# Moving work across the start of an attention core, and one PSUM bank per mode in a mode loop

### Which function is being tuned?

```python
def rmsnorm(x, scale, eps=1e-08):
    norm = jnp.sqrt(jnp.sum(x * x, axis=-1, keepdims=True)) / x.shape[-1] ** 0.5
    return scale * (x / (norm + eps))
...
xx = jnp.concatenate([jnp.zeros_like(h[:, :1]), h[:, :-1]], axis=1)
xq = h * tm_q + xx * (1 - tm_q)          # xk, xv_, xg in the same way
q, k, v = xq @ Wq.T, xk @ Wk.T, xv_ @ Wv.T
g = jax.nn.sigmoid(xg @ Wg.T)
q, k = jnp.exp(rmsnorm(q, rms_scale)), jnp.exp(rmsnorm(k, rms_scale))
lam = jnp.exp(-jnp.exp(time_decay)).reshape(Hh, Dd)
# for every token t:
A = lam[None, :, :, None] * A + kt[..., None] * vt[..., None, :]
z = lam[None] * z + kt
St = jnp.einsum('bhi,bhij->bhj', qt, A)
Zt = jnp.einsum('bhi,bhi->bh', qt, z)
...
att = (S / Zs[..., None]).reshape(Bx, Tx, Cx)
att = g * att @ Wo.T
```

```python
rec = 1.0 / (g[:, :, None] - Lam[:, None, :])
def cau(v):
    return jnp.einsum('hn,hln->hl', v, rec)
k00, k01, k10, k11 = cau(a0 * b0), cau(a0 * b1), cau(a1 * b0), cau(a1 * b1)
```

### Which lines change?

In attention, the products of the near pairs of distance 2 and 3, the sums of the weights, their reciprocal, its spreading over the channels and the multiplication into the gate move from the end of `operands` into `core` (steps 2 to 6, the gate behind step 7). The next batch's key projection moves out of `core` step 0 to the end of `operands`, ahead of the query projection, and has banks 0 and 1. The squares of q and k go to the buffers of `xm`, so that `z` and `qz` have buffers of their own. The squares' sums, root transposes and exponentials of the next batch come one step earlier; the transposition of its tokens comes earlier too. In the mode loop, four modes have four banks and four pairs of semaphores in place of two. The diff is cut: at most one line around a changed one is shown, and hunks that only rename or move a helper are left out.

```diff
@@ -481,12 +481,13 @@
         q, kk = m.sb("q", [P, SEQ]), m.sb("k", [P, SEQ])
-        sq = [m.sb(f"sq{j}", [P, SEQ]) for j in range(2)]
-        z, qz = sq
+        sq = xm[0:2]
+        z, qz = m.sb("z", [P, SEQ]), m.sb("qz", [P, SEQ])
 
         tmp = xm[3][:, 0:n_near(1)]
+        tmp2, tmp3 = hs[:, 1:1 + n_near(2)], hs[:, 1 + n_near(2):1 + n_near(1)]
         v = m.sb("v", [P, TILES, P])
...
@@ -515,7 +516,7 @@
         RB = (6, 7, 6, 7)
-        PROJ = (4, 5, 6, 7)
+        PROJ = ((4, 5), (0, 1))
         with nc.Block() as block:
@@ -586,9 +587,9 @@
                         c = slice(HALF * j, HALF * j + HALF)
-                        act.wait_ge(S["proj"], 4 * b + 2 * a + j + 1)
-                        nc.scalar.copy((q, kk)[a][:, c], PS[:, PROJ[2 * a + j], :])
-                        nc.scalar.activation(sq[a][:, c], PS[:, PROJ[2 * a + j], :], ACT.Square).then_inc(S["projc"], 1)
+                        act.wait_ge(S["proj"], 4 * b + 2 * (1 - a) + j + 1)
+                        nc.scalar.copy((q, kk)[a][:, c], PS[:, PROJ[a][j], :])
+                        nc.scalar.activation(sq[a][:, c], PS[:, PROJ[a][j], :], ACT.Square).then_inc(S["projc"], 1)
 
@@ -619,6 +620,7 @@
                         keep_turned(b + 1)
+                        keep_proj(b + 1, 1, False)
                         keep_proj(b + 1, 0, False)
@@ -638,16 +640,12 @@
                         if not last:
-                            if k_ == 0:
-                                keep_proj(b + 1, 1, False)
                             if k_ == 1:
                                 residual(b + 1)
-                            if k_ == 6:
-                                exponential(b + 1, 0)
-                            if k_ == 7:
-                                exponential(b + 1, 1)
+                            if k_ in (5, 6):
+                                exponential(b + 1, k_ - 5)
 
...
@@ -686,13 +684,14 @@
 
-                def project(b, a):
-                    pe.wait_ge(S["mix"], 4 * b + a + 1)
-                    for j in range(2):
-                        if a == 0:
-                            pe.wait_ge(S["hs"], 2 * b + j + 1)
-                        mm(PS[:, PROJ[2 * a + j], :], k[("Wq", "Wk")[a]][:, :], xm[a][:, HALF * j:HALF * j + HALF],
-                           start=True, stop=True).then_inc(S["proj"], 1)
+                def project(b):
+                    for a in (1, 0):
+                        pe.wait_ge(S["mix"], 4 * b + 2 - a)
+                        for j in range(2):
+                            if a == 0:
+                                pe.wait_ge(S["hs"], 2 * b + j + 1)
+                            mm(PS[:, PROJ[a][j], :], k[("Wq", "Wk")[a]][:, :], xm[a][:, HALF * j:HALF * j + HALF],
+                               start=True, stop=True).then_inc(S["proj"], 1)
 
@@ -731,6 +730,8 @@
                             pe.wait_ge(S["qn"], 4 * b + 4)
+                            if not first:
+                                pe.wait_ge(S["rg"], b)
                         elif not first:
@@ -749,6 +750,8 @@
                     ins.then_inc(S["kt"], 1)
+                    if not last:
+                        turn(b + 1, False)
 
@@ -764,26 +767,29 @@
                     ins.then_inc(S["u"], 1)
+                    pe.wait_ge(S["nearc"], 3 * b + 2)
                     if not last:
-                        turn(b + 1, False)
-                    pe.wait_ge(S["nearc"], 3 * b + 1)
-                    pe.wait_ge(S["qz"], b + 1)
+                        project(b + 1)
+
+                def last_pairs(b):
+                    pe.wait_ge(S["near23"], b + 1)
                     mm(PS[:, 6, :], heads[:, :], near[2], start=True, stop=True)
 
-                    pe.wait_ge(S["nearc"], 3 * b + 2)
+                def weight_sums(b):
+                    pe.wait_ge(S["nearc"], 3 * b + 3)
                     for t in range(TILES):
-                        ins = mm(PS[:, 0, HEADS * t:HEADS * t + HEADS], qz[:, P * t:P * t + P], pick[:, :], start=True, stop=True, skip_group_check=True)
+                        ins = mm(PS[:, 6, HEADS * t:HEADS * t + HEADS], qz[:, P * t:P * t + P], pick[:, :], start=True, stop=True, skip_group_check=True)
                     ins.then_inc(S["Zs"], 1)
+
+                def spread_sums(b, last):
+                    pe.wait_ge(S["rz"], b + 1)
                     if not last:
-                        project(b + 1, 0)
-
-                    pe.wait_ge(S["rz"], b + 1)
-                    pe.wait_ge(S["um"], b + 1)
+                        pe.wait_ge(S["qn"], 4 * b + 8)
                     for t in range(TILES):
                             n = HEADS * t + h
-                            ins = mm(PS[DH * h:DH * h + DH, 2 + t // 4, P * (t % 4):P * (t % 4) + P], rz[:, n:n + 1].broadcast_to([P, DH]),
+                            ins = mm(PS[DH * h:DH * h + DH, 6 + t // 4, P * (t % 4):P * (t % 4) + P], rz[:, n:n + 1].broadcast_to([P, DH]),
                                      k["ident"][:, :], start=True, stop=True, skip_group_check=True)
@@ -818,14 +824,16 @@
                             elif k_ == 0 and name == "B":
-                                pe.wait_ge(S["rg"], b + 1)
+                                pe.wait_ge(S["um"], b + 1)
+                            elif k_ == 0 and not last:
+                                pe.wait_ge(S["projc"], 4 * b + 6)
                             scores(k_, hs_, "score" + name)
                                 if not last:
-                                    pe.wait_ge(S["projc"], 4 * b + 6)
+                                    pe.wait_ge(S["projc"], 4 * b + 8)
                                 else:
@@ -833,23 +841,26 @@
                             values(k_ - 1)
-                        if not last:
-                            if k_ == 0:
-                                pe.wait_ge(S["nearc"], 3 * b + 3)
-                                project(b + 1, 1)
-                            if k_ == 2:
-                                squares(b + 1)
-                            if k_ == 5:
-                                roots(b + 1, 0)
-                            if k_ == 6:
-                                roots(b + 1, 1)
+                        if k_ == 1 and not last:
+                            squares(b + 1)
+                        if k_ == 2:
+                            if not last:
+                                pe.wait_ge(S["ssv"], b + 2)
+                            last_pairs(b)
+                        if k_ == 3:
+                            weight_sums(b)
+                        if k_ == 4:
+                            pe.wait_ge(S["rz"], b + 1)
+                        if k_ in (4, 5) and not last:
+                            roots(b + 1, k_ - 4)
+                        if k_ == 6:
+                            spread_sums(b, last)
                     pe.wait_ge(S["maskA"], KS // 2 * (b + 1))
                 turn(0, True)
-                project(0, 0)
-                project(0, 1)
+                project(0)
                 squares(0)
@@ -905,21 +916,25 @@
 
+
                 def operands(b, first, last):
-                    st = Steps(dve, S["dveO"], b, 10)
+                    st = Steps(dve, S["dveO"], b, 8)
                     dve.wait_ge(S["exp"], 2 * b + 2)
                         finish(b - 1)
                     pair(1).then_inc(S["near1"], 1)
                     pair(2)
-                    pair(3).then_inc(S["qz"], 1)
+                    pair(3).then_inc(S["near23"], 1)
                     for l, h in enumerate(LEVELS):
...
@@ -946,25 +958,26 @@
                         dve.wait_ge(S["diff"], b + 2)
+                        mixed(b + 1, 1)
                         mixed(b + 1, 0)
-                        mixed(b + 1, 1)
-                    dve.wait_ge(S["Zs"], b + 1)
-                    nc.vector.reciprocal(rz[:, :], PS[:, 0, 0:TILES * HEADS]).then_inc(S["rz"], 1)
+                    st.close()
+
+                def last_near(st, b):
                     dve.wait_ge(S["nearp"], 3 * b + 3)
-                    tmp2, tmp3 = tmp[:, 0:n_near(2)], tmp[:, n_near(2):n_near(1)]
                     TT(cut(2, tmp2), cut(2, PS[:, 6, :]), earlier(2), ALU.mult)
 
+                def gate(b):
                     dve.wait_ge(S["rzb"], b + 1)
                     dve.wait_ge(S["gsb"], b + 1)
-                    STT(out=rg[:, :], in0=rg[:, :], scalar=1.0, in1=two_banks(2), op0=ALU.add, op1=ALU.mult).then_inc(S["rg"], 1)
-                    st.close()
+                    STT(out=rg[:, :], in0=rg[:, :], scalar=1.0, in1=two_banks(6), op0=ALU.add, op1=ALU.mult).then_inc(S["rg"], 1)
 
                     stm = Steps(dve, S["dveM"], b + 1, 1)
+                    stc = Steps(dve, S["dveC"], b, 2)
                     for k_ in range(KS):
@@ -973,18 +986,25 @@
                                see[:, P * lo:P * hi].unsqueeze(1).broadcast_to([P, h1 - h0, (hi - lo) * P]), ALU.mult).then_inc(S["mask" + name], 1)
```

(66 more changed lines are left out.)

### What does the profiler show before the change?

The page is one execution under the profiler, slowest core; times in us unless marked ns, Lnnn a source line. Parts: engine busy times, 40 slices in busy tenths (PEclk is TensorE's granted clock), DMA queues, the critical chain, the costliest instruction groups (busy, mean ns, idle before and its releaser), DMA issues. The chain is left out here.

```text
span 1752.3 us, 26364 instructions
## 1 busy us (share of the span) xinstructions
PE 1346.3 (77%) x9481; PEld 1053.3 (60%) x9481; DVE 1067.6 (61%) x2370; ACT 619.0 (35%) x1187; POOL 451.8 (26%) x300
## 2 busy tenths in 40 slices
PE   5547988988988879996466668977738988967886
PEld 3425765766766656762466656765537877853443
DVE  3828658758757743446776677557244578653543
ACT  2544544444445324433567732322200100013342
POOL 0014414414514400000000007888721223300110
PEclk9958889889889879997555557978858999987998
DMA  3000000000000001113000002433551000000011
GB/s 126 1 13 1 1 1 0 0 0 0 0 0 0 0 1 36 31 42 100 10 0 0 0 1 67 68 53 62 149 120 62 0 1 1 0 0 12 25 30 30
DMA packets 59993, 45.78 MB, mean 26 GB/s; under 512 B 13639, under 2 KB 54426, under 8 KB 58906
## 3 DMA queue, kind: packets, MB, share of 16 engines
q1 hardware_dynamic: 48644, 36.27, 6.8%
q0 software_dynamic: 11264, 8.66, 3.7%
q10 hardware_dynamic: 22, 0.01, 0.0%
HBM read 27.88 MB, written 17.04 MB: 26 GB/s over the span
## 5 line engine op out<-in xcount | busy, mean ns | idle before, releaser
L1511 POOL DMA_INDIRECT ex_sel<-rows,moe_lists x64 | 76.7, 1199 | 466.5 <-DVE moe_lists L1547 447.2
L1309 PE MATMUL banks<-moe_W,all_LM 128*128 (+1 forms) x512 | 117.2, 424 | 59.8 <-DVE all_HX L1413 56.7
L1309 PEld LDWEIGHTS banks<-moe_W,all_LM 128*128 128x128 f32 x512 | 112.3, 332 | 61.1 <-issue 58.0
L2328 PE MATMUL banks<-sc_YF,sc_inv 128*128 128x256 f32 x448 | 104.4, 398 | 24.3 <-POOL sc_YF L2371 24.3
L1451 POOL DMA_INDIRECT acc<-moe_y,moe_lists x64 | 108.2, 1691 | 29.7 <-issue 18.6
L974 DVE TENSOR_TENSOR at_pm<-banks,at_see 128x768 f32<-128x768 f32 x64 | 58.3, 953 | 92.0 <-PE banks L796 92.0
L2328 PEld LDWEIGHTS banks<-sc_YF,sc_inv 128*128 128x128 f32 x448 | 89.7, 201 | 39.0 <-issue 18.2
L796 PE MATMUL banks<-at_qc,at_kc 32*128 32x128 f32 x1280 | 95.1, 340 | 12.9 <-DVE at_rg L963 7.0
L633 ACT COPY at_pm<-banks 32x128 f32<-32x128 f32 (+1 forms) x192 | 56.4, 294 | 126.7 <-PE banks L796 124.8
L796 PEld LDWEIGHTS banks<-at_qc,at_kc 32*128 32x128 f32 x1280 | 77.7, 229 | 35.4 <-issue 14.1
L2361 ACT COPY all_HX<-banks 128x512 f32<-128x512 f32 x32 | 18.8, 586 | 213.1 <-PE banks L2328 141.9
(11 more groups left out here) (505 smaller groups left out, 3316.3 us busy)
## 6 DMA issues: line engine op xcount, KB each, us to landing
tok_tok<-in_x SPq DMA_DIRECT2D x4, 1024.0 KB, 7.8
acc<-all_HX SPq DMA_DIRECT2D x16, 256.0 KB, 2.3
rows<-rl_xn SPq DMA_DIRECT2D x16, 256.0 KB, 2.4
ex_W<-in_L_ffn_W SPq DMA_DIRECT2D x16, 256.0 KB
out<-ff_yo SPq DMA_DIRECT2D x16, 256.0 KB, 2.3
all_LM<-in_c_fwd SPq DMA_DIRECT2D x1, 2816.0 KB, 10.7
sc_inv<-in_c_inv SPq DMA_DIRECT2D x1, 2816.0 KB, 10.2
ex_sel<-rows,moe_lists POOLq DMA_INDIRECT x64, 2.9
```

The costliest lines, as they stand in the source:

```text
L1309: ins = nc.tensor.matmul(ps[u % 2][:, q, :], R[u][:, P * q:P * q + P], W2[:, i * 4 + u, :, :].rearrange("p a b -> p (a b)"), start=True, s ...
L1511: nc.gpsimd.indirect_dma_start(sel[e % 2][:, c, :], None, rows, bass.IndirectOffsetOnAxis(ap=lists[:, e, c:c + 1], axis=0)).then_inc(s_gat ...
L2328: ins = nc.tensor.matmul(pz[j % 4][:, W_ * h:W_ * h + W_], inv[:, at[c, h] + mat, :], YF[:, c, src, :], start=(n == 0), stop=(n == 2 * len ...
```

### What were the times without the change?

| what | value |
| --- | --- |
| time, median of 3 | 1751.47 us (1750.94 to 1755.11) |
| the profiled execution: its time, its span | 1754.1 us, 1752.3 us |
| busy, share of the span | PE 77%, DVE 61%, ACT 35%, POOL 26% |
| one attention batch (290 to 355 us) | 65 us: PE busy 56.37, DVE 46.99, ACT 30.13, POOL 23.01; granted clock 0.87 |
| products of near pairs of distance 2 and 3 on PE, one batch | 1.12 us and 0.59 us |
| one pass of the mode loop | 904.40 to 915.92 us |
| mode loop (852 to 1034 us) | 182 us: PE busy 125.01, DVE 129.85, ACT 125.16; granted clock 0.50 |

### What was expected?

Attention was taken as two serial phases, bound by VectorE before the core and TensorE in it; the mode loop by its cycle from sums to products. 1751.5 + 38 - 18 gave about 1771 us; predicted 1770, range 1738 to 1794.

### What happened to the run time?

New time over old: 1.015, so slower.

The changed kernel took 1779.26 us (median; 1769.18 to 1788.58), the kernel before 1751.22 us: a ratio of 1.015, 95% interval 1.0106 to 1.0194. It is slower by 28 us in the medians, 26 by the ratio, and its runs lie 19 us apart where those of before lie 4 us apart.

What follows compares the result with a forecast made beforehand.

Steps and rivals of the forecast that it cites:

- attention at +38 us: Attention, seven batches: the prediction put the change at about +40 us, allowed +20 to +55, and entered +38 in its sum.
- the mode loop at -18 us: Mode loop, 16 passes: a bank per mode starts the sums about 1.15 us earlier each pass, gaining 18 us.
- The forecast's list of what enters the core: Attention core: pair products (1.12 + 0.59 us), weight sums (1.84) and spreading (2.34) enter, 5.9 us; gate adds 1.2 before the scan.
- The attention term, +6 us per batch: One attention batch: -2.0 core start, +5.9 TensorE work, +1.2 gate, +1.0 wait, making +6 us.
- The start of the core: Attention, second score step: about 2 us earlier, not 6, as both projections must first be made and copied out on ScalarE.
- The wait ahead of the weight sums: Attention core: TensorE's weight sums wait perhaps 1 us per batch for VectorE.
- The way in which it could have ended faster: Attention: fewer TensorE gaps mean less low clock, the added 6 us vanish, about 1733 us; chance of faster 0.27.
- That the clock would stay at its low level: Mode loop: TensorE's clock was expected to stay at 0.50 of full.

### Why was the prediction right?

The forecast was 1770 us, 1738 to 1794, slower with a chance of 0.63. Measured: 1779 us. The direction held, and so did both terms of the sum: attention at +38 us, for which the runs show 43 us, and the mode loop at -18 us, for which they show 17 us. Several items within the attention term were wrong, some too high and some too low, and it is in part luck that they made each other good.

**The main cause of the slowdown: TensorE's work that had been free was put where TensorE sets the pace.** A batch of attention is a phase in which VectorE works almost without a gap, from its running sum `z` (the scan) to the mixed tokens of the next batch, followed by the core, in which TensorE does. The products of the near pairs of distance 2 and 3 and the weight sums (2.1 and 1.95 us on TensorE in a quick batch) ran under VectorE's state chain before and run in the core now, with a wait for VectorE of 2.12 us between them. With these two put back ahead of the projections, and VectorE's share with them, the kernel took 1752.4 us in place of 1779.3 us: 27 us of the 43 us that the attention part costs. The forecast's list of what enters the core was right: products, sums, spreading (2.4 us) and the gate's 1.2 us behind the last masks, measured as 1.05 us between masks and scan.

**The 43 us.** With the mode loop's part alone the kernel took 1736.2 us, with both parts 1779.3 us (45 us by the ratios to the kernel before, 0.9894 and 1.015). 27 us of that come back with products and sums put back. With VectorE's scaling made one step earlier the medians fall by another 8 us, on the changed kernel (1771.5 us) and on the one with products and sums put back (1744.2 us); in both pairs the intervals overlap, so this share is less certain. The last 8 us, of the spreading, the gate and the rearranged start, were not separated.

**The attention term, +6 us per batch, was right in size (42 us over seven batches in the traces), not in its make-up.** A quick batch is only 3.6 us longer than before (68.3 against 64.7 us): 2.7 us less at the core's start and 3.0 us less in VectorE's phase, 8.2 us more in the core and 1.1 us more between last masks and scan. Seven times 3.6 us is 25 us. Three batches at a lower clock add 13.6 us and the first one, in which VectorE's phase did not shrink, 3.6 us.
- The start of the core was said to be 2 us shorter; it is 2.7 us shorter (12.43 to 9.73 us). That the time saved there would be 2 and not 6, because both projections must first be copied out by ScalarE, held.
- The wait ahead of the weight sums was put at 1 us; it is 2.12 us. VectorE's masks of step 3 (1.82 us) and the two products behind them stand in front of it.
- A wait was missed: the root transposes moved one step ahead on TensorE and the scaling on VectorE did not, so TensorE stands 2.20 us per batch at the second transposes. It could be read from the diff: `roots` went from steps 5 and 6 to 4 and 5, `scaled` stayed at 5 and 6 behind the masks.
- VectorE's phase had no term in the sum, as if it stayed at 26.9 us; it fell to 24.0 us in the quick batches: the scan from 3.66 to 2.28 us and the decayed copies of q from 4.91 to 3.09 us. GpSimd is further ahead with its operations there (see the last section). This gain is easily lost: with products and sums put back the phase was 25.1 to 26.9 us, and with the scaling earlier 26.6 us in most batches. With the near pairs added ahead of the masks of step 3, the wait of 2.12 us went, the phase grew to 26.6 us, and the kernel took 1774.7 us, within the scatter of the changed one. So each of these repairs returned less than the work or the wait that it removed from the core. That it is GpSimd's place in time shows where it was held back until the last masks: the phase was 27.8 us in most batches and the kernel took 1804.9 us.
- The clock was left out of the sum. Before, each batch but the first had the same 0.87. In the changed kernel batches with 0.88 to 0.90 take 68.2 to 68.4 us, and the three with 0.82 to 0.86 take 71.6 to 75.2 us for the same instructions, with TensorE busy 57.7 to 60.4 in place of 54.5 us. In the longest of them 1.1 us are a longer scan. That the runs lie 19 us apart fits such batches, but only one execution was profiled.

**The way in which it could have ended faster** (closer packing keeps the clock up and the added work vanishes) had something in it: the best batches have 0.90 in place of 0.87. It did not carry, since even those are 3.6 us longer than before and others lose clock.

**The mode loop, -18 us: right in mechanism and size.** A third mode's sums waited for VectorE to empty a bank although their reciprocal was ready. With four banks the loop went from 175.7 to 161.1 us between its first and last search test, which is 0.94 us for each of 15.5 passes where 1.15 were forecast; the sums start 1.05 us earlier against the product they read. The loop's part alone gave a ratio of 0.9894, or 17 us in the medians. That the clock would stay at its low level held: 0.50 in both kernels.

### What carries over to other kernels?

Before moving work out of a crowded stretch, ask which engine sets the pace in the stretch that receives it: some 4 us of TensorE work per batch that were free under VectorE's chain cost 27 us over eight batches, wait included, once they stood in TensorE's own stretch. When one engine's half of a hand-over moves a step, move the other engine's half too, or the step turns into a wait (2.2 us per batch here). A bank that is awaited while the data are ready is a cheap thing to look for: two more banks in a loop of 16 passes gave 17 us. And after a repair, measure the neighbouring phase too: closing TensorE's waits in the core made VectorE's phase up to 3 us longer here, because its scan met GpSimd's operation again.

### What did the runs show of the hardware that was not expected?

**VectorE and GpSimd take turns.** VectorE's scan reads two tensors in SBUF. It takes 2.28 us when GpSimd has no operation under way at its start, and otherwise ends about 2.2 us behind the end of GpSimd's operation. The kernel before, timeline:

```profile
327.68 2.00 POOL L540 TENSOR_TENSOR at_dk<-at_k,at_rpw 128x1024 f32<-128x1024 f32 x1 [9.62 <-ACT at_k L602]
328.17 3.66 DVE L911 TENSOR_TENSOR_SCAN at_sq<-at_pw,at_k 128x1024 f32<-128x1024 f32 x1
...
329.64 4.33 POOL L542 TENSOR_TENSOR at_xm<-at_q,at_k 128x1024 f32<-128x1024 f32 x1
```

GpSimd's first operation ends at 329.68; 2.2 us later, at 331.83, the scan does. GpSimd's next product begins at 329.64 and takes 4.33 us, 2.1 us of them behind the scan's end; in the changed kernel, ahead of the scan, it takes 2.37 us. With GpSimd held back until the last masks the same pair reads 3.17 and 4.34 us: the operation ahead of the scan ended at 356.63 and the scan at 358.76. With the near pairs ahead of the masks the scan took 3.33 us, again 2.2 us from the end of GpSimd's operation at 271.48. So the profile shows this waiting inside an operation's own time and not as idle time before it. One of VectorE's operations with an operand in PSUM was not touched: the operation on `dv` and two banks right behind the scan took 1.22 us in all these kernels, beside GpSimd's work. The Trainium skill's page "SBUF — State Buffer", section "SBUF: two separate sides", states that an operation of VectorE with two SBUF inputs and one of GpSimd that reads SBUF share one pair of ports, as an exclusive lock for the whole instruction; these rows agree with it.

**TensorE's clock fell while TensorE was busy.** Windows of the changed kernel in its longest batch, first two of 2 us around one fall, then two longer ones:

```profile
448.00:450.00 2.00, 1.77 (x40) 1.46 (x40) 0.79 (x1) 1.98 (x5) 0.00 (x0) 1.00 0.00 0
452.00:454.00 2.00, 2.00 (x11) 2.00 (x11) 0.00 (x0) 0.00 (x0) 0.00 (x0) 0.50 0.00 0
...
451.00:462.00 11.00, 11.00 (x83) 8.63 (x86) 2.14 (x10) 4.95 (x14) 2.90 (x1) 0.53 0.00 0
465.00:472.00 7.00, 6.66 (x40) 6.22 (x40) 2.23 (x6) 1.73 (x6) 0.00 (x0) 0.51 0.00 0
```

and what TensorE did there, from the timeline:

```profile
438.69 3.78 PE L693 MATMUL banks<-at_xm,all_Wk 128*128 128x512 f32 x4 [5.13 <-DVE at_xm L881]
...
450.01 5.65 PE L701 MATMUL banks<-all_ones,at_xm 128*128 128x1 f32 x32
...
465.34 3.58 PE L782 MATMUL banks<-at_pick,at_qz 128*128 128x4 f32 x16 [2.14 <-DVE at_hs L968]
```

The long stretches are at the 1.2 GHz level, the windows before the fall at full clock. The clock fell four times in this batch. It fell at 438 us, behind the wait of 5.13 us ahead of the key projection, and at 465 us, behind the wait of 2.14 us ahead of the weight sums. In between, at about 451.5 us, it fell while TensorE was in the middle of 32 instructions that are one column wide, and it stayed low until about 462 us. The fourth fall came at 479 us, behind the wait of 2.20 us ahead of the second root transposes. In the batch from 272.4 us on the clock fell at about the same four places, but stayed low for about 3 us each time, and the one-column instructions took 3.73 us and the weight sums 1.95 us. The Trainium skill's page "TensorE: Matmul & The Clock Gate", section "HAM oscillation — how this bites in real kernels", tells of a clock that drops in gaps of the matmul stream. The falls at 438, 465 and 479 us agree with it; the one at 451.5 us does not, as TensorE was recorded busy 2.00 of 2 us from 450 to 452 and again from 452 to 454 us. Why the clock stayed low for longer in some batches only was not tried.
